# Six of forty hidden-layer chunks formed on ACT, DVE and POOL in another way, and new places for every step

## The chip, the cores and the metric

The kernel runs on the 8 cores of one Trainium2 chip. Each core takes 4 of the 32 sequences and runs the same program on them; nothing passes between cores. The time is the device time of the slowest core, in microseconds (us). The engines of a core are PE (matrix products), DVE and POOL (elementwise work), ACT (activation functions and copies) and SP (which only issues DMAs here). Each runs its own list of instructions in order and waits on semaphores for the others.

## What is computed

For each sequence of 256 tokens with 128 features: a layer norm, attention with 16 heads of 8, and beside it a mixture of 16 experts (the best 2 for each token) with one shared expert, all added to the input.

```python
xn = layernorm(x)
# attention
q, k = rope(xn @ wq.T), rope(xn @ wk.T)            # 16 heads of 8
probs = softmax(q @ k.T / sqrt(8))
attn = (probs @ (xn @ wv.T)) @ wo.T
# experts: hidden size 64 each, one shared expert of 256
gates = softmax(xn @ Wg.T); scores, inds = top_k(gates, 2); scores /= scores.sum()
h = silu(xn @ We_gate.T) * (xn @ We_up.T)
y = sum(scores * take(h @ We_down.T, inds))
y += sigmoid(xn @ Wsg.T) * (silu(xn @ Ws_gate.T) * (xn @ Ws_up.T)) @ Ws_down.T
out = x + attn + y
```

## The kernel before

Each core's 4 sequences are called batches b = 0 to 3. The hidden layer of all experts together is 1280 wide, cut into 10 chunks of 128 rows a batch, so 40 chunks n = 0 to 39. A chunk of 128 rows by 256 tokens is made by a chain over four engines:

- PE, step `up` n (line 439, six products): the gate half and the up half of the chunk, side by side in one of two PSUM banks, `gu_bank[n % 2]`.
- ACT, step `tanh` n (L734): tanh of half the gate half.
- DVE, step `act` n (L868): (tanh + 1) times the gate half, which is twice its silu. Then step `hidden_u` n (L876): that times the up half. Both read the PSUM bank; after `hidden_u` n the bank is free, and `up` n+2 waits for that.
- POOL, step `gated` n (L965): times the weight of the chunk's expert for each token, `gates_b`, into the SBUF tile `hidden`.
- PE, step `down` n (L599): the second layer, summed over 10 chunks in `y_bank`.

Attention runs beside this. `scan` b,s (L518) forms the scores of head s, DVE takes their row maxima (L854), `max` (L527, L702, L860) turns the maxima round and a DMA puts them into two rows of the key and query tiles. `main` b,s (L508) forms the scores again with the maxima subtracted, ACT takes the exponential (L713), `pv` (L543) multiplies by the values, `out`, `outT` and `wo` (L555, L563, L572) end the attention. `scan`, `rope`, `max`, `out` and `wo` share the two banks `v_bank`, `main`, `xnT`, `vg` and the `gates` steps the two banks `a_bank`; a fill waits until the fill two before it has been read. The routing of a batch is seven short steps on DVE, `gating` 0 to 6 (L773 to L812); step 1 holds the pair of operations that write `gap` (L778, L779). `rope` and `parts` (L840, L385, L388, L392, and L693, L696 on ACT) make the query and key rows, which go through DRAM. `warm` steps (L448, 8 products each) are products of zeros that nothing reads. At the start DVE and POOL subtract rounded weights from the weights (`split`, L412), after ACT has rounded them (`round`, L628).

The order on each engine is written out by hand. A table gives each step its place among all steps of that engine, and `placed` sorts them. Nothing moves at run time. So the order is fixed, and a step that waits holds all that stands behind it on its engine.

In the last batch the attention's output is added to the input first (`wo` 3, L913), and the expert sum last (`partial` 3, L889), which writes `result`. In the other batches it is the other way round. `store_out` (L1028) sends `result` out.

## Time and profile before

| | us |
|---|---|
| median of 3 runs (lowest, highest) | 131.79 (131.67, 131.94) |
| the profiled execution | 131.74 |
| its span on the slowest core, 3 | 130.0 |
| spans of all cores | 128.4 to 130.0 |
| busy PE / DVE / ACT / POOL on core 3 | 124.4 / 97.5 / 78.6 / 57.3 |

The span runs from a core's first instruction to its last; 1.7 us of the execution lie around it. Times in rows count from the span's start. A matmul's row is longer than the step to the next one, since products overlap: of a group of products the distance between starts is the cost.

### The profile page before, as it was taken

Reading aid. Unit: us, or ns where it says so; the run is one execution under the profiler, and the core shown is the slowest. Engines: PE = TensorE matmul, PEld = TensorE weight load, DVE = VectorE, ACT = ScalarE, POOL = GpSimd, SP = SyncE. Lnnn points to the kernel's source line nnn. Section 1 sums busy time; section 2 is a strip of 40 time slices with the busy share of each in tenths; the row PEclk is TensorE's granted clock in tenths of the full one; section 3 lists DMA queues with packets and bytes.
Section 4 is the critical chain, followed back from the end, with each engine's and each line's share of the span. In section 5 each row is a group of like instructions: output and inputs, shape, how many; then the busy total and the mean of one; then the engine's idle time right before and its main releaser. Section 6 shows DMA issues by size and latency. Waiting matters only on the chain.

```text
span 130.0 us, 3394 instructions; the slowest of 8 cores (128.4 to 130.0 us)
## 1 busy us (share of the span) xinstructions
PE 124.4 (96%) x1182; PEld 102.3 (79%) x1182; DVE 97.5 (75%) x277; ACT 78.6 (61%) x196; POOL 57.3 (44%) x73
## 2 busy tenths in 40 slices
PE   6999699998999999999999999999999999999991
PEld 4789599997878996697969667978769877978791
DVE  6249999668999999988799898598967184450671
ACT  7954867485434587464576764658465657677420
POOL 6643724779996335922855000000992014340440
DMA  3899622814170690425002370086101940010101
GB/s 63 137 278 305 217 77 67 202 28 120 64 166 21 145 216 10 125 61 165 26 8 72 85 192 28 3 230 137 42 11 45 230 96 0 3 40 8 40 1 40
DMA packets 7233, 12.34 MB, mean 95 GB/s; under 512 B 1147, under 2 KB 5425, under 8 KB 6449
## 3 DMA queue, kind: packets, MB, share of 16 engines
q1 hardware_dynamic: 6880, 12.05, 36.4%
q8 instruction: 9, 0.15, 0.5%
q10 hardware_dynamic: 337, 0.09, 0.3%
q14 instruction: 7, 0.06, 0.2%
HBM read 9.91 MB, written 2.15 MB: 93 GB/s over the span
## 4 chain that ended last, share of the span: by engine, by line
PE 83%; DVE 6%; DMA 5%; SPq 2%; issue 1%; ACT 0%; ACTq 0%
PE gu_bank L439 21%; PE y_bank L599 14%; PE pv_bank L543 12%; PE a_bank L508 12%; PE v_bank L518 11%; DMA xin<-x 5%; PE v_bank L439 4%; PE a_bank L497 3%; PE a_bank L477 1%; PE v_bank L572 1%; PE v_bank L555 1%; PE v_bank L527 1%; DVE act L868 1%; DVE gap L778 1%; PE a_bank L563 1%
## 5 line engine op out<-in xcount | busy, mean ns | idle before, releaser
L713 ACT ACTIVATE probs<-a_bank 128x512 f32<-128x512 f32 x64 | 37.3, 596 | 20.0 <-PE a_bank L508 18.7
L965 POOL TENSOR_TENSOR const<-hidden_u,gates_b 128x256 f32<-128x256 f32 x40 | 28.5, 734 | 41.8 <-DMA gates_b<-gates_dram 28.0
L854 DVE TENSOR_REDUCE neg_max<-v_bank 128x2 f32<-128x512 f32 x64 | 42.5, 685 | 4.0 <-PE v_bank L518 3.3
L439 PE MATMUL gu_bank<-xnT_high,weights_high 128*128 128x256 f32 x80 | 25.5, 318 | 1.2 <-DVE hidden_u L876 1.2
L868 DVE SCALAR_TENSOR_TENSOR act<-tanh,gu_bank 128x256 f32<-128x256 f32 x40 | 16.3, 412 | 13.6 <-ACT tanh L734 13.6
L518 PE MATMUL v_bank<-rows 123*128 123x256 bf16 x128 | 23.9, 274 | 0.4 <-DVE neg_max L854 0.4
L599 PE MATMUL y_bank<-const 128*128 128x128 f32 x160 | 23.6, 276 | 0.0
L508 PE MATMUL a_bank<-rows 125*128 125x256 bf16 x128 | 23.6, 274 | 0.0
L439 PE MATMUL gu_bank<-xnT_low,weights_high 128*128 128x256 f32 x80 | 22.5, 282 | 0.0
L439 PE MATMUL gu_bank<-xnT_high,weights_low 128*128 128x256 f32 x80 | 22.4, 281 | 0.0
L734 ACT ACTIVATE tanh<-gu_bank 128x256 f32<-128x256 f32 x40 | 15.1, 380 | 10.9 <-PE gu_bank L439 9.0
L599 PEld LDWEIGHTS y_bank<-const 128*128 128x128 f32 x160 | 20.5, 191 | 1.2 <-issue 0.8
L439 PEld LDWEIGHTS gu_bank<-xnT_high,weights_high 128*128 128x128 f32 x80 | 15.1, 189 | 2.6 <-issue 2.1
L876 DVE TENSOR_TENSOR hidden_u<-act,gu_bank 128x256 f32<-128x256 f32 x40 | 16.4, 412 | 0.3
L543 PE MATMUL pv_bank<-probs,values 128*18 128x256 f32 x256 | 16.6, 382 | 0.0
L439 PEld LDWEIGHTS gu_bank<-xnT_low,weights_high 128*128 128x128 f32 x80 | 15.2, 190 | 0.0
L439 PEld LDWEIGHTS gu_bank<-xnT_high,weights_low 128*128 128x128 f32 x80 | 15.1, 189 | 0.0
L518 PEld LDWEIGHTS v_bank<-rows 123*128 123x128 bf16 x128 | 10.6, 98 | 4.8 <-DVE neg_max L854 2.9
L508 PEld LDWEIGHTS a_bank<-rows 125*128 125x128 bf16 x128 | 10.4, 98 | 4.0 <-ACT probs L713 1.3
L448 PE MATMUL y_bank<-warm_zeros 128*128 128x256 bf16 x72 | 10.9, 319 | 1.1 <-DVE warm_zeros L817 1.1
L543 PEld LDWEIGHTS pv_bank<-probs,values 128*18 128x18 f32 x256 | 6.2, 97 | 6.4 <-issue 2.2
L448 PEld LDWEIGHTS y_bank<-warm_zeros 128*128 128x128 bf16 x72 | 8.0, 115 | 3.0 <-DVE warm_zeros L817 1.1
(88 smaller groups left out, 156.3 us busy)
## 6 DMA issues: line engine op xcount, KB each, us to landing
gates_b<-gates_dram SPq DMA_DIRECT2D x6, 576.0 KB, 7.5
const<-consts SPq DMA_DIRECT2D x6, 256.0 KB, 7.3
parts_dram<-parts SPq DMA_DIRECT2D x4, 384.0 KB, 2.8
rows<-parts_dram SPq DMA_DIRECT2D x8, 192.0 KB
rows<-parts_dram SPq DMA_DIRECT2D x4, 256.0 KB
const<-consts SPq DMA_DIRECT2D x1, 704.0 KB, 8.8
...
```

The costliest lines, as they stand in the source:

```text
L439: last = mm(dst, w[i], x_parts[j], start=(n == 0), stop=(n == len(PASSES) - 1))
L448: mm(y_bank[:, 0:WARM_COLS], warm_zeros[:, 0:P], warm_zeros[:, :], start=True, stop=True)
L508: last = mm(dst[:, t * S:(t + 1) * S], krows[b % DEPTH][0:MAIN_ROWS, s, t * P:(t + 1) * P], qrows[b % DEPTH][0:MAIN_ROWS, s, :], start=Tru ...
L518: last = mm(dst[:, t * S:(t + 1) * S], qrows[b % DEPTH][0:SCAN_ROWS, s, t * P:(t + 1) * P], krows[b % DEPTH][0:SCAN_ROWS, s, :], start=Tru ...
L543: last = mm(pv_bank[HPAD * g:HPAD * g + SHARE * HCOLS, pack * S:(pack + 1) * S], values[:, b, t, s, :], probs[:, s % PB, t, :], start=(t = ...
L599: last = mm(y_bank[:, t * D:(t + 1) * D], hidden[:, ch, t * P:(t + 1) * P], wd[:, ch, :], start=(ch == 0 and t == 0), stop=(ch == CHUNKS - ...
L713: act_fn(probs[:, s % PB, :, :], src[:, :].rearrange("p (t s) -> p t s", t=T), ACT.Exp, scale=SCALE).then_inc(a_free, 1)
L734: act_fn(tanh[:, n % 2, :], gu_bank[n % 2][:, 0:S], ACT.Tanh, scale=0.5).then_inc(tanh_done, 1)
L854: v.tensor_reduce(neg_max[:, half, at, :], src[:, :].rearrange("p (t k) -> p t k", t=T), AX_X, ALU.max, negate=True).then_inc(v_free, 1)
L868: v.scalar_tensor_tensor(out=act[:, n % 2, :], in0=tanh[:, n % 2, :], scalar=1.0, in1=gu_bank[n % 2][:, 0:S], op0=ALU.add, op1=ALU.mult)\
L876: v.tensor_tensor(hidden_u[:, n % HU, :], act[:, n % 2, :], gu_bank[n % 2][:, S:2 * S], ALU.mult).then_inc(hidden_u_done, 1)
L965: g.tensor_tensor(hidden[:, ch, :], hidden_u[:, n % HU, :], gates_b[b % DEPTH][:, min(ch, PAIRS), :], ALU.mult).then_inc(hidden_done, 1)
```

## The change

The chunks n = 3, 7, 11, 15, 19 and 23 are now called LIGHT, the other 34 PLAIN. In a LIGHT chunk ACT copies the up half out of PSUM after the tanh (`up_copy`, into one of three buffers). POOL multiplies that copy by the expert's weight (`weigh`, into one of two buffers). DVE forms only (tanh + 1) times the gate half and calls that `hidden_u`. POOL's `gated` multiplies the two. So one DVE operation of 128x256 goes, and one on ACT and one on POOL come. `up` n+2 then waits for `hidden_u` n and for `up_copy` n.

Besides this, one of nine `warm` steps goes, the last batch ends as the others do (`partial` 3 before `wo` 3), `store_out` 0 stands behind `send_shift` 3,1 on SP, and all tables of places are new.

```diff
+LIGHT = tuple(range(3, 24, 4))
+PLAIN = tuple(n for n in range(NCH) if n not in LIGHT)
-WARMS = 9
+WARMS = 8
...
-    "warm": (0, 1, 2, 3, 4, 6, 12, 13, 17),
+    "warm": (0, 1, 2, 3, 5, 11, 14, 27),
...
                     if n > 1:
                         pe.wait_ge(hidden_u_done, n - 1)
+                    if n - 2 in LIGHT:
+                        pe.wait_ge(up_copied, LIGHT.index(n - 2) + 1)
...
+                elif name == "up_copy":
+                    (n,) = index
+                    k = LIGHT.index(n)
+                    act_e.wait_ge(gu_filled, n + 1)
+                    if k >= 3:
+                        act_e.wait_ge(weighed, k - 2)
+                    act_fn(up_copy[:, k % 3, :], gu_bank[n % 2][:, S:2 * S], ACT.Copy).then_inc(up_copied, 1)
...
                 elif name == "hidden_u":
                     (n,) = index
-                    dve.wait_ge(act_done, n + 1)
                     if n >= HU:
                         dve.wait_ge(hidden_done, n - HU + 1)
-                    v.tensor_tensor(hidden_u[:, n % HU, :], act[:, n % 2, :], gu_bank[n % 2][:, S:2 * S],
-                                    ALU.mult).then_inc(hidden_u_done, 1)
+                    if n in LIGHT:
+                        dve.wait_ge(tanh_done, n + 1)
+                        dve.wait_ge(up_copied, LIGHT.index(n) + 1)
+                        v.scalar_tensor_tensor(out=hidden_u[:, n % HU, :], in0=tanh[:, n % 2, :], scalar=1.0,
+                                               in1=gu_bank[n % 2][:, 0:S], op0=ALU.add, op1=ALU.mult)\
+                            .then_inc(hidden_u_done, 1)
+                    else:
+                        dve.wait_ge(act_done, PLAIN.index(n) + 1)
+                        v.tensor_tensor(hidden_u[:, n % HU, :], act[:, PLAIN.index(n) % 2, :],
+                                        gu_bank[n % 2][:, S:2 * S], ALU.mult).then_inc(hidden_u_done, 1)
...
+                    if name == "weigh":
+                        k = LIGHT.index(n)
+                        pool.wait_ge(up_copied, k + 1)
+                        if k > 1:
+                            pool.wait_ge(hidden_done, LIGHT[k - 2] + 1)
+                        g.tensor_tensor(up_w[:, k % 2, :], up_copy[:, k % 3, :], weight, ALU.mult).then_inc(weighed, 1)
+                    else:
+                        pool.wait_ge(hidden_u_done, n + 1)
+                        if n in LIGHT:
+                            pool.wait_ge(weighed, LIGHT.index(n) + 1)
+                            weight = up_w[:, LIGHT.index(n) % 2, :]
```

The order on three engines, as the program now has it. DVE at the start, before, from the split of the first piece of weights:

```order
L412 TENSOR_TENSOR weights_low<-const,weights_high 128x512
L773 MAX top<-logits 128x8 x2
L777 MAX_INDEX top_at<-top,logits 128x8 x2
L778 TENSOR_TENSOR gap<-top 128x2
L779 TENSOR_SCALAR gap<-logits 128x2
L763 BN_AGGR moments<-stats 128x2 x2
L840 TENSOR_TENSOR rope_c<-v_bank0,const 128x512
L840 TENSOR_TENSOR rope_s<-v_bank1,const 128x512
L385 TENSOR_TENSOR qk<-rope_c,rope_s 128x512
L868 SCALAR_TENSOR_TENSOR act<-tanh,gu_bank0 128x256
L868 SCALAR_TENSOR_TENSOR act<-tanh,gu_bank1 128x256
L876 TENSOR_TENSOR hidden_u<-act,gu_bank0 128x256
```

and now, from the row behind that split:

```order
L795 MAX top<-logits 128x8 x2
L785 BN_AGGR moments<-stats 128x2 x2
L862 TENSOR_TENSOR rope_c<-v_bank0,const 128x512
L799 MAX_INDEX top_at<-top,logits 128x8 x2
L800 TENSOR_TENSOR gap<-top 128x2
L801 TENSOR_SCALAR gap<-logits 128x2
L862 TENSOR_TENSOR rope_s<-v_bank1,const 128x512
L890 SCALAR_TENSOR_TENSOR act<-tanh,gu_bank0 128x256
L394 TENSOR_TENSOR qk<-rope_c,rope_s 128x512
L906 TENSOR_TENSOR hidden_u<-act,gu_bank0 128x256
L804 CAST top_atf<-top_at 128x4
L890 SCALAR_TENSOR_TENSOR act<-tanh,gu_bank1 128x256
```

The statistics of batch 1's norm (`moments`) and `rope_c` have moved ahead of the search for the best experts and the `gap` pair, the first `act` ahead of `qk`, and the second `act` behind `hidden_u` 0.

POOL at the start, from the second filling of `rows1`, before (the row `weights_low` is the step `split`, two of which are merged at the end):

```order
L948 TENSOR_TENSOR xnT_low<-xnT_full,xnT_high 128x256
L412 TENSOR_TENSOR weights_low<-const,weights_high 128x512
L940 TENSOR_TENSOR rstd<-var_eps,minus_half 128x2
L943 TENSOR_TENSOR centre<-neg_mean,rstd 128x2
L412 TENSOR_TENSOR weights_low<-const,weights_high 128x512
L948 TENSOR_TENSOR xnT_low<-xnT_full,xnT_high 128x256
L412 TENSOR_TENSOR weights_low<-const,weights_high 128x512 x2
```

and now, from the first filling on:

```order
L954 MEMSET rows1 128x2048
L970 TENSOR_TENSOR xnT_low<-xnT_full,xnT_high 128x256
L954 MEMSET rows1 128x2048
L962 TENSOR_TENSOR rstd<-var_eps,minus_half 128x2
L965 TENSOR_TENSOR centre<-neg_mean,rstd 128x2
L421 TENSOR_TENSOR weights_low<-const,weights_high 128x512
L970 TENSOR_TENSOR xnT_low<-xnT_full,xnT_high 128x256
L421 TENSOR_TENSOR weights_low<-const,weights_high 128x512
L394 TENSOR_TENSOR qk<-rope_c,rope_s 128x512
```

The norm's `rstd` and `centre` of batch 1 stand ahead of the first `split`, a step of `parts` (`qk`) between the second and third.

PE at the end, from the last product of `up` 39, before:

```order
L439 MATMUL gu_bank1<-xnT_high,weights_low 128x256
L599 MATMUL y_bank<-const 128x128 x4
L563 MATMUL a_bank1<-const,heads 128x128 x2
L599 MATMUL y_bank<-const 128x128 x4
L572 MATMUL v_bank1<-const,out_t 128x128 x2
L599 MATMUL y_bank<-const 128x128 x4
```

and now, from the last `main`:

```order
L517 MATMUL a_bank0<-rows0 128x256 x2
L552 MATMUL pv_bank<-probs,values 18x256 x16
L610 MATMUL y_bank<-const 128x128 x4
L564 MATMUL v_bank0<-const,heads_t 128x128 x4
L610 MATMUL y_bank<-const 128x128 x8
L572 MATMUL a_bank1<-const,heads 128x128 x2
L610 MATMUL y_bank<-const 128x128 x4
L581 MATMUL v_bank1<-const,out_t 128x128 x2
```

All `up` steps are done earlier, six `down` steps stand between `out` 3 (`v_bank<-const,heads_t`) and the end, and `wo` 3 (`v_bank<-const,out_t`) is PE's last step.

At PE's start four `warm` steps instead of five stand ahead of `xnT` 0. Between `up` 1 and `up` 2 stand now `warm` 5 and `xnT` 1 (before: `warm` 6 and 7), between `up` 2 and `up` 3 `warm` 6 (before: `xnT` 1), and of the steps behind `up` 3 one is a `warm`, as before.

## Rows read from the trace of the kernel before

**Rows 1.** The cores view: each core's span and clock.

```profile
core 0: 129.2 us, clock 1.000
...
core 2: 128.4 us, clock 0.999
core 3: 130.0 us, clock 1.000
...
core 5: 129.0 us, clock 1.000
```

**Rows 2.** The page's busy times: engine, us busy, share of span, instructions.

```profile
PE 124.4 (96%) x1182; PEld 102.3 (79%) x1182; DVE 97.5 (75%) x277; ACT 78.6 (61%) x196; POOL 57.3 (44%) x73
```

**Rows 3.** Timeline of PE at the program's start: start, length, row, [idle before].

```profile
15.83 0.36 PE L439 MATMUL gu_bank<-xnT_high,weights_high 128*128 128x256 f32 x1 [1.21 <-DVE hidden_u L876]
...
16.76 0.37 PE L439 MATMUL gu_bank<-xnT_high,weights_high 128*128 128x256 f32 x1
...
17.55 1.05 PE L448 MATMUL y_bank<-warm_zeros 128*128 128x256 bf16 x8
```

**Rows 4.** Timeline of DVE on core 3, from the second input's landing.

```profile
9.97 0.48 DVE L757 BATCH_NORM_STATS2 stats<-xin 128x6 f32<-128x128 f32 x2 [1.78 <-DMA xin<-x]
...
11.25 0.09 DVE L777 MATCH_VALUE_LOAD top_at<-top,logits 128x8 f32 x1
...
11.56 1.01 DVE L778 TENSOR_TENSOR gap<-top 128x2 f32<-128x2 f32 x1
...
12.56 0.23 DVE L763 BATCH_NORM_AGGREGATE moments<-stats 128x2 f32<-128x6 f32 x2
12.72 0.65 DVE L840 TENSOR_TENSOR rope_c<-v_bank,const 128x512 f32<-128x512 f32 x1
13.30 0.67 DVE L840 TENSOR_TENSOR rope_s<-v_bank,const 128x512 f32<-128x512 f32 x1
14.00 0.69 DVE L385 TENSOR_TENSOR qk<-rope_c,rope_s 128x512 f32<-128x512 f32 x1
14.61 0.74 DVE L868 SCALAR_TENSOR_TENSOR act<-tanh,gu_bank 128x256 f32<-128x256 f32 x2
15.27 0.41 DVE L876 TENSOR_TENSOR hidden_u<-act,gu_bank 128x256 f32<-128x256 f32 x1
```

**Rows 5.** The same on core 2: gap and hidden_u.

```profile
10.98 0.14 DVE L778 TENSOR_TENSOR gap<-top 128x2 f32<-128x2 f32 x1
...
13.83 0.41 DVE L876 TENSOR_TENSOR hidden_u<-act,gu_bank 128x256 f32<-128x256 f32 x1
```

**Rows 6.** Timeline of POOL on core 3 in the same stretch.

```profile
11.46 1.10 POOL L412 TENSOR_TENSOR weights_low<-const,weights_high 128x512 fp32r<-128x512 f32 x1 [1.81 <-ACT weights_high L628]
13.11 0.69 POOL L940 TENSOR_TENSOR rstd<-var_eps,minus_half 128x2 f32<-128x2 f32 x1 [0.56 <-ACT var_eps L675]
13.88 0.19 POOL L943 TENSOR_TENSOR centre<-neg_mean,rstd 128x2 f32<-128x2 f32 x1
14.03 1.61 POOL L412 TENSOR_TENSOR weights_low<-const,weights_high 128x512 fp32r<-128x512 f32 x1
```

**Rows 7.** Groups by line: busy us, mean ns of one, idle before.

```profile
L876 DVE TENSOR_TENSOR hidden_u<-act,gu_bank 128x256 f32<-128x256 f32 x40 | 16.4, 412 | 0.3
L734 ACT ACTIVATE tanh<-gu_bank 128x256 f32<-128x256 f32 x40 | 15.1, 380 | 10.9 <-PE gu_bank L439 9.0
L965 POOL TENSOR_TENSOR const<-hidden_u,gates_b 128x256 f32<-128x256 f32 x40 | 28.5, 734 | 41.8 <-DMA gates_b<-gates_dram 28.0
```

**Rows 8.** Timeline of PE's weight loads: those that waited for the scans.

```profile
31.82 0.11 PEld L518 LDWEIGHTS v_bank<-rows 123*128 123x128 bf16 x2 [0.56 <-DVE neg_max L854]
...
38.66 0.11 PEld L518 LDWEIGHTS v_bank<-rows 123*128 123x128 bf16 x2 [0.20 <-DVE neg_max L854]
```

**Rows 9.** Stretches: busy of PE, PEld, DVE, ACT, POOL, clock, DMA.

```profile
40.00:50.00 10.00, 10.00 (x88) 9.16 (x86) 10.00 (x28) 6.83 (x20) 4.04 (x6) 1.00 0.58 123
```

**Rows 10.** Timeline of DVE at the end.

```profile
127.37 0.42 DVE L889 TENSOR_TENSOR result<-y_bank,partial 128x256 f32<-128x256 f32 x1 [0.47 <-PE y_bank L599]
```

More of the change, by code:

```diff
@@ L192 @@
-    "parts": (9, 13, 17),
-    "partial": (88, 165, 189, 211),
-}
-POOL_COUNTS = {"gated": (NCH,), "split": (SPLITS_ON_POOL,), "pad": (PADS_ON_POOL,), "rstd": (B,), "xnT_low":
-               (B,), "parts": (PARTS_ON_POOL, (0, 2, 4))}
+    "rope": (6, 8, 20, 23, 53, 63, 91, 103),
+    "max": (60, 78, 94, 115, 142, 151, 168, 186),
+    "out": (133, 174, 191, 203),
+    "wo": (185, 199, 202, 205),
+    "scan": (44, 46, 49, 50, 52, 55, 57, 58, 59, 62, 64, 66, 67, 69, 71, 73, 76, 80, 81, 83, 84, 86, 87, 89, 96,
+            99, 100, 102, 105, 106, 108, 111, 112, 113, 118, 119, 121, 124, 126, 127, 129, 131, 134, 135, 136,
+            137, 141, 147, 153, 154, 155, 157, 160, 161, 162, 163, 166, 167, 171, 172, 176, 180, 181, 182),
@@ L197 @@
+    "parts": (10, 16, 19),
+    "partial": (92, 159, 196, 204),
+}
+POOL_COUNTS = {"gated": (NCH,), "weigh": (LIGHT,), "split": (SPLITS_ON_POOL,), "pad": (PADS_ON_POOL,), "rstd":
+               (B,), "xnT_low": (B,), "parts": (PARTS_ON_POOL, (0, 2, 4))}
 POOL_PLACES = {
-    "gated": (12, 15, 16, 17, 20, 21, 22, 24, 25, 28, 32, 33, 34, 35, 36, 38, 39, 40, 42, 44, 45, 46, 47, 48, 49,
-             50, 51, 52, 53, 54, 55, 56, 57, 58, 59, 60, 61, 62, 63, 64),
-    "split": (4, 6, 9, 8),
-    "pad": (2, 0, 18, 23),
@@ L202 @@
-    "rstd": (1, 5, 10, 19),
-    "xnT_low": (3, 7, 26, 27),
-    "parts": (11, 13, 14, 29, 30, 31, 37, 41, 43),
+    "gated": (13, 14, 17, 20, 21, 23, 24, 25, 28, 30, 33, 36, 37, 38, 43, 44, 45, 47, 48, 49, 50, 52, 53, 54, 55,
+             56, 57, 58, 59, 60, 61, 62, 63, 64, 65, 66, 67, 68, 69, 70),
+    "weigh": (18, 22, 31, 39, 41, 51),
+    "split": (5, 7, 9, 12),
+    "pad": (3, 1, 35, 19),
+    "rstd": (0, 4, 11, 27),
+    "xnT_low": (2, 6, 16, 32),
+    "parts": (8, 10, 15, 26, 29, 34, 40, 42, 46),
```

182 lines of the change are left out of this document (85 added, 97 removed).

## Prediction

> **What bounds the kernel now.** First the cores: all run at full clock, and core 3 ends last, 1.6 us behind core 2 [rows 1]. Then the busy times: PE has 124.4 us of work in 130.0 [rows 2]. Its own waits are one of 1.21 us for `hidden_u` at the start [rows 3] and small ones for the row maxima, seen best in the weight loads between 31 and 39 us: four, the first of 0.56 and the last of 0.20 us, 1.24 in all [rows 8]. DVE is full at that time, 10.00 of 10 us between 40 and 50 [rows 9]. From 42 us on I find no wait of PE above 0.1 us, up to its end. So the kernel ends when PE has worked through its list, and the end moves only with (a) the time at which that unbroken run begins, (b) the work that stands in it, (c) the waits between 31 and 42 us, and (d) what follows the last product.
>
> **The begin of the run (a, b).** On core 3 the run begins with `up` 2 at 15.83, which waited for `hidden_u` 0, and `up` 3 starts at 16.76 [rows 3]. DVE is late there for this reason: its `gap` operation, two numbers a partition, starts at 11.56, just behind POOL's `split` (11.46, 1.10 us), and takes 1.01 us, up to that operation's end [rows 4, 6]. On core 2 it starts before POOL's and takes 0.14 us, and `hidden_u` 0 starts at 13.83 in place of 15.27 [rows 4, 5]. Five of the eight cores show such a hold of this pair, and theirs are the five longest spans, 129.2 to 130.0; the other three end at 128.4 to 129.0 [rows 1].
>
> The Trainium skill ("SBUF — State Buffer", section "Who interferes with whom") says that a DVE operation with two SBUF inputs and a GpSimd operation that reads SBUF exclude each other for a whole instruction, whichever starts first. By that rule, the trace agrees: `gap` ended with POOL's operation, and a `split` of POOL that met DVE's `qk` took 1.61 us instead of 1.10 [rows 6]. The rule also makes each `weigh` a chance for one more hold; that is in rival 3, priced from rows.
>
> The new order on DVE changes the geometry. The norm's `moments` follow the maximum search at about 11.2, `rope_c` 0.16 later at 11.3 (12.56 to 12.72 before), the search 0.6 later at 11.9, and `gap` 0.31 behind it at 12.2 [rows 4]. POOL's `rstd` comes 0.55 us after `moments`, so from 11.7 to 12.4, and its first `split` 0.92 us behind `rstd`'s start, at 12.6 [rows 6]. `gap` may be held until 12.4, not by 1.1 us. `rope_s` then starts at 12.6 in place of 13.30, the first `act` 0.6 later at 13.2, `qk` 0.33 later, held by `split` until 13.7, `hidden_u` 0 at 14.2. With its 0.41 us and 0.15 to PE (15.68 to 15.83), `up` 2 starts at 14.75: 1.1 us earlier.
>
> Most of this is not kept. Between `up` 2 and `up` 3 there is now a `warm` step instead of `xnT` 1: 0.79 us of `up` (15.83 to 16.62) and 0.89 of `warm` (17.55 to the next step at 18.44) put `up` 3 at 16.4 against 16.76 [rows 3]. `hidden_u` 1, which `up` 3 waits for too, is done at 15.6 by the same spacing. Behind `up` 3 both lists hold the same work, one `warm` each. The removed `warm` was one of those ahead of the wait, and gives nothing by itself. Sum of (a) and (b): -0.4 us on core 3. On core 2, where nothing was held, the same walk gives `up` 3 some 0.3 us later than now; it has 1.6 us to spare [rows 1].
>
> **The light chunks.** DVE loses six operations of 0.412 us, 2.5 us; ACT gains six copies, nearest the tanh of the same shape, 0.380 each, 2.3 us; POOL gains six products of 0.734, 4.4 us [rows 7]. ACT idles 39% and POOL 56% of the span [rows 2], so I put these at nothing, with this cover: behind `up_copy` on ACT stand exponentials that PE's `a_bank` fills wait for, one fill ahead; the bounds are 0 and, without cover, six times 0.38. The chain that frees a `gu_bank` becomes shorter, by 0.412 - 0.380 or so. `weigh` 11 waits on POOL for the gates of batch 1, and `xnT_low` 3, `gated` 10 and a step of `parts` stand behind it; their readers on PE come some 5 us later, so a late DMA costs nothing up to that. PE is not the engine that gets lighter, so of DVE's 2.5 us only what ends a wait of PE counts: at most (c).
>
> **The waits between 31 and 42 us (c).** Only chunks 3, 7 and 11 are ahead of or in this stretch, and the other moves undo part of it: two `rope` steps of batch 2 are now between the scans of batch 0, 0.6 us of DVE each (12.72 to 13.30) [rows 4]. Stepping through both lists with these durations I get hand-overs of 0.1 to 0.4 us at `rope` 2,0, `max` 0,0, `scan` 0,9 and `scan` 0,10, some 1.2 to 1.5 us in all against 1.24 before. After 42 us DVE falls behind PE nowhere. Term: 0, with bounds -1.2 (all vanish) and +0.5 (my hand-overs doubled where two follow each other).
>
> **The tail (d).** Before, the last product is `down` 39, and `result` starts at 127.37, right behind it [rows 10]. Now `wo` 3 is last. `partial` 3 follows `down` 39, 0.45 us earlier, and takes the same 0.42 us as `result` [rows 10], so it is ready as `wo` 3 ends: 0, within 0.1. `wo` 2 on DVE must wait for the store of `wo` 1, and `out` 3 stands behind it; four `down` steps, 1.8 us of PE, cover that.
>
> **Sum.** 131.74 - 0.4 + 0 + 0 = 131.34 for the profiled execution; the median lies 0.05 above it: 131.4.
>
> **The rivals.**
> 1. PE's list is what it was and the moves cancel: new hand-overs (`gates_b` behind the late `vg` 1, `up` 8 behind the last `split`, the scans) take the 0.4 back. Then 131.6 to 132.0, say 131.75. For it: every engine's total but DVE's is unchanged or larger, and PE is 96% busy [rows 2]. Against it: the hold of 1.01 us on the slowest cores is real and its place goes.
> 2. DVE's relief also takes the waits of 31 to 39 us: 131.4 - 1.0 = 130.4. For it: DVE was full there [rows 9]. Against it: only 3 chunks lie so early, 1.2 us of DVE, and the two `rope` steps take that much.
> 3. Slower: `gap` or the operation behind it, now 1 us later, falls behind the first `split` on POOL again. Then `rope_s` starts at 13.7 and not 12.6, `up` 2 at 15.8, and the `warm` step behind it, no longer filling a wait, puts `up` 3 at 17.5, 0.75 later than before. A hold by a `weigh` of 0.73 us [rows 7] in the stretch where PE waits for DVE (chunks 3 and 7) would cost as much once. One hold in full gives 131.74 + 0.75 = 132.5, half of one 132.1, the middle 132.3. For it: five of eight cores show the hold now. Against it: `split` has moved behind `rstd`. It decides where `split` starts: earlier than DVE's 12.5 on any of the eight cores, a margin of only 0.1 to 0.3 us.
> 4. The copies don't relieve DVE, since ACT comes too late with them and DVE waits as long: that gives rival 1's time.
>
> **How the numbers follow.** Forecast 0.44 (130.9 to 131.55), rival 1 with 4 0.28, rival 2 0.10, rival 3 0.18. This kernel's measurement can tell about 0.2%, 0.26 us, from no change: faster is below 131.53, slower above 132.05. Faster: 0.40 of the forecast, 0.10 of rival 2 and 0.01 of rival 1's fast edge, less what rounds off: 0.49. Slower: rival 3's 0.18 and 0.04 of rival 1: 0.22. Same: 0.29. The range runs from 130.6, which leaves out the fast half of rival 2, to 132.3, which leaves out the slow half of rival 3.
>
> **What would show it.** `gap` on the slowest core at about 12.2 us and under 0.4 us long; `hidden_u` 0 near 14.2, `up` 2 near 14.75, `up` 3 near 16.4; spans of the cores closer together than 1.6 us, the shortest longer than before. DVE some 2.5 us less busy, ACT 2.3 and POOL 4.4 more. PE's waits for row maxima again 1.0 to 1.5 us. `result` within 0.1 us of PE's last product. The forecast is wrong if `up` 3 lies after 16.8 (rival 3), if the weight loads wait under 0.5 us in all between 30 and 42 us (rival 2), or if PE shows waits after 45 us.

## The result, and the profile after

| | before | after |
|---|---|---|
| median of 20 runs (lowest, highest), us | 131.53 (131.17, 132.11) | 132.26 (131.30, 133.29) |
| ratio, 95% interval | | 1.0047 (1.0028 to 1.0066) |
| the profiled execution; slowest core's span | 131.74; 130.0 (core 3) | 132.21; 130.4 (core 4) |
| medians over timed runs of shortest, mean and slowest core | 128.45, 129.27, 129.85 | 128.50, 129.34, 130.40 |

The change makes the kernel 0.47% slower. The forecast was 131.4 and faster; the time lies in the range, on the wrong side. The last row before is from 16 runs that were taken beside a repeat of the changed kernel (e0 below). It says where to look: the slowest core is 0.55 us longer, the mean and the shortest hardly. In the repeat itself the three medians are 128.70, 129.64 and 130.30, so 0.25, 0.37 and 0.45 us above the kernel before: the slowest core loses most, but not alone. In some executions of either kernel the cores of one die get a lower clock and take longer; the ratios leave these out.

The cores view after (span, clock), to set against [rows 1]:

```profile
core 1: 128.4 us, clock 0.998
...
core 3: 129.0 us, clock 0.997
core 4: 130.4 us, clock 1.000
core 5: 128.4 us, clock 1.000
...
core 7: 129.5 us, clock 1.000
```

And the page's busy times, to set against [rows 2]:

```profile
PE 123.6 (95%) x1174; PEld 101.2 (78%) x1174; DVE 98.3 (75%) x271; ACT 80.4 (62%) x202; POOL 60.3 (46%) x79
```

PE has 0.8 us less work (a `warm` is gone), ACT 1.8 and POOL 3.0 more. DVE has six operations less and is not less busy: over eight cores its `act` and `hidden_u` together fell from 33.0 to 30.5 us, and small operations that are held by POOL more often now (`gap`, `gap_one`, `picked`, `top_atf`, `qk`) grew by 2.1.

**The start went as walked.** PE on core 4 (start, length, row, idle before), as in [rows 3]:

```profile
14.12 0.36 PE L448 MATMUL gu_bank<-xnT_high,weights_high 128*128 128x256 f32 x1 [0.67 <-DVE hidden_u L906]
...
15.71 0.36 PE L448 MATMUL gu_bank<-xnT_high,weights_high 128*128 128x256 f32 x1
```

DVE on core 3, as in [rows 4]:

```profile
9.50 0.49 DVE L779 BATCH_NORM_STATS2 stats<-xin 128x6 f32<-128x128 f32 x2 [1.40 <-DMA xin<-x]
...
11.68 0.14 DVE L800 TENSOR_TENSOR gap<-top 128x2 f32<-128x2 f32 x1
...
12.74 1.03 DVE L394 TENSOR_TENSOR qk<-rope_c,rope_s 128x512 f32<-128x512 f32 x1
13.69 0.41 DVE L906 TENSOR_TENSOR hidden_u<-act,gu_bank 128x256 f32<-128x256 f32 x1
```

`gap` is 0.14 or 0.15 us long on all eight cores; `up` 2 begins at 13.7 to 14.3 and `up` 3 at 15.3 to 15.9 (before: 15.36 to 16.76), 0.41 us earlier on the mean core and 0.86 on the latest. Not all of this is the order's. DVE works without a gap from the landing of the second input on (the `stats` row, 9.97 on core 3 before and 9.50 now), and from there `up` 2 comes 4.75 us later and `up` 3 6.34, to 0.02, on all eight cores. Before, `up` 3 came 5.96 us behind that landing on the three cores without a hold and 6.58 to 6.87 on the five with one. The input landed 0.29 us earlier on the mean core of this profile. In the other profiles with this start it landed at 8.7 to 10.1 us, so that part is chance. The order itself gives 0.12 us on the mean core: up to 0.5 on a core that had a hold, and 0.38 lost on one that had none. The tail is even too: PE's last product, `partial` 3, `result`, 0.1 us longer than before.

**What PE waits for now.** The waits view of PE on core 4 (us in total, times, longest):

```profile
PE a_bank L517 <- DMA rows<-shift: 1.3, 2, 0.8
```

Two waits for a DMA, at places where no core waited more than 0.14 us before. The DMA is the one that carries the row maxima, shifted, into the key rows; `main` 0,0 and `main` 2,8 are the first products that read them. PE's timeline on core 4, and the same two products on core 5:

```profile
40.48 0.61 PE L517 MATMUL a_bank<-rows 125*128 125x256 bf16 x4 [0.78 <-DMA rows<-shift]
...
92.25 0.39 PE L517 MATMUL a_bank<-rows 125*128 125x256 bf16 x2 [0.49 <-DMA rows<-shift]
```

```profile
39.55 0.60 PE L517 MATMUL a_bank<-rows 125*128 125x256 bf16 x4
...
90.26 0.38 PE L517 MATMUL a_bank<-rows 125*128 125x256 bf16 x2
```

Core 4 ends 2.1 us behind core 5, and 1.6 of that are these two waits. From here on I give the wait of a step as the distance from the matmul before it, less the shortest distance found between two steps of these kinds (that adds about 0.15 us to the row's idle time). At `main` 0,0: cores 4, 7, 3 waited 0.94, 0.58, 0.25 us; at `main` 2,8: cores 4, 0, 7, 2 waited 0.65, 0.46, 0.24, 0.18; the others nothing. From `up` 3 to the end a core without such waits (core 5) takes 112.68 us; before, all cores took 113.07 to 113.26, but for core 4, which waited at `main` 0,8 (113.68).

**What that adds up to.** Two things account for nearly all of the differences between the cores: the two waits above, and two later hand-overs from DVE, at `scan` 1,9 (up to 0.19 us) and `rope` 3,1 (0.06 on core 5, up to 0.34 on the others). Core 5's 112.68 us, with each core's own waits added, gives the stretch from `up` 3 to the end on all eight cores within 0.14 us: on core 4 1.59 for the DMA and 0.47 for the hand-overs make 114.74, measured 114.71. On the mean core it is 0.41 and 0.33.

**Why they come late.** With times of issue and landing: before, on core 3, the rows for `main` 0,0 landed 1.6 us ahead of it (40.99 and 42.58), and those for `main` 2,8 1.3 us ahead (92.81 and 94.12). Now PE reaches `main` 0,0 at 39.1 to 39.8, and the rows, issued at 36.8 to 37.4, have landed at 38.80 to 40.44, by core. It reaches `main` 2,8 at 90.3 to 91.6, and the rows land at 89.4 to 92.2. The new order of PE has used up the distance. (Before, SP issued its row for `main` 2,8 only at 91.10 on core 3, behind the gate loads' landing, and it landed in 1.7 us.) The DMA itself moves 4 KB. The DMA view of core 5 from 80.8 to 86 us (KB each, median us from issue to landing):

```profile
gates_b<-gates_dram SPq DMA_DIRECT2D x2, 576.0 KB, 6.7
rows<-shift ACTq DMA_DIRECT2D x1, 4.0 KB, 5.0
rows<-shift SPq DMA_DIRECT2D x1, 4.0 KB, 5.5
```

It is issued behind two gate loads of 576 KB that are still under way, and takes 5.0 to 6.8 us by core. At `main` 0,0 it is the row loads of batch 1 that are under way. Stretches of one us on core 4, then on core 5 (busy of PE, PEld, DVE, ACT, POOL, clock, DMA share, GB/s):

```profile
37.00:38.00 1.00, 1.00 (x9) 0.79 (x8) 1.00 (x3) 0.67 (x5) 0.49 (x1) 1.00 0.71 156
38.00:39.00 1.00, 1.00 (x11) 0.88 (x10) 0.81 (x3) 0.00 (x0) 0.00 (x0) 1.00 0.28 66
39.00:40.00 1.00, 0.71 (x7) 0.41 (x5) 1.00 (x4) 0.00 (x0) 0.90 (x1) 1.00 0.69 147
```

```profile
37.00:38.00 1.00, 1.00 (x9) 0.80 (x8) 1.00 (x3) 0.67 (x5) 0.49 (x1) 1.00 0.11 25
38.00:39.00 1.00, 1.00 (x11) 0.88 (x10) 0.81 (x3) 0.00 (x0) 0.00 (x0) 1.00 0.05 8
```

The engines do the same to the hundredth; only the DMA engines differ. On core 5 they are nearly idle from 37 us on, when the shift is issued; on core 4 they run through.

**Theory A**: waits for DMAs, of a length that differs by core and by run, ate the start's gain. Rivals: **B**, the six chunks cost it; **C**, DVE's later hand-overs (0.31 to 0.34 us at `rope` 3,1 on six cores, 0.19 at `scan` 1,9 on four); **E**, PE only waits elsewhere for what it gains at the start.

### The profile page after: what moved, and what is told of

It reads as the page before. It is cut to its first block, busy times and chain, and to the rows that moved or that the text cites. A ratio compares the mean times of both kernels' runs of the same rounds, so it can differ in the third digit from the quotient of the medians.

```text
span 130.4 us, 3399 instructions; the slowest of 8 cores (128.4 to 130.4 us)
## 1 busy us (share of the span) xinstructions
PE 123.6 (95%) x1174; PEld 101.2 (78%) x1174; DVE 98.3 (75%) x271; ACT 80.4 (62%) x202; POOL 60.3 (46%) x79
## 4 chain that ended last, share of the span: by engine, by line
PE 75%; DMA 13%; DVE 7%; issue 2%; SPq 2%; ACT 0%; DVEq 0%
PE gu_bank L448 19%; PE y_bank L610 12%; PE pv_bank L552 11%; PE a_bank L517 10%; PE v_bank L527 9%; DMA rows<-shift 8%; DMA xin<-x 5%; PE a_bank L506 4%; PE v_bank L448 3%; DVE neg_max L876 2%; PE y_bank L457 1%; PE v_bank L564 1%; PE v_bank L581 1%; PE a_bank L486 1%; DVE qk L394 1%
## 5 line engine op out<-in xcount | busy, mean ns | idle before, releaser
L998 POOL TENSOR_TENSOR const<-hidden_u,gates_b 128x256 f32<-128x256 f32 x34 | 24.1, 730 | 37.5 <-DMA gates_b<-gates_dram 19.4
L448 PE MATMUL gu_bank<-xnT_high,weights_high 128*128 128x256 f32 x80 | 25.6, 320 | 0.7 <-DVE hidden_u L906 0.7
L517 PE MATMUL a_bank<-rows 125*128 125x256 bf16 x128 | 22.9, 274 | 1.3 <-DMA rows<-shift 1.3
L527 PE MATMUL v_bank<-rows 123*128 123x256 bf16 x128 | 23.3, 274 | 0.0
L610 PE MATMUL y_bank<-const 128*128 128x128 f32 x160 | 22.9, 275 | 0.0
L747 ACT ACTIVATE tanh<-gu_bank 128x256 f32<-128x256 f32 x40 | 15.1, 380 | 10.9 <-PE gu_bank L448 10.1
L890 DVE SCALAR_TENSOR_TENSOR act<-tanh,gu_bank 128x256 f32<-128x256 f32 x34 | 14.0, 412 | 8.5 <-ACT tanh L747 8.5
L552 PE MATMUL pv_bank<-probs,values 128*18 128x256 f32 x256 | 16.4, 382 | 0.0
L517 PEld LDWEIGHTS a_bank<-rows 125*128 125x128 bf16 x128 | 11.0, 98 | 4.6 <-DMA rows<-shift 1.8
L906 DVE TENSOR_TENSOR hidden_u<-act,gu_bank 128x256 f32<-128x256 f32 x34 | 13.8, 411 | 0.8
L457 PE MATMUL y_bank<-warm_zeros 128*128 128x256 bf16 x64 | 9.5, 310 | 1.1 <-DVE warm_zeros L839 1.1
L457 PEld LDWEIGHTS y_bank<-warm_zeros 128*128 128x128 bf16 x64 | 6.8, 112 | 2.6 <-DVE warm_zeros L839 1.1
```

The source lines that it names most:

```text
L448: last = mm(dst, w[i], x_parts[j], start=(n == 0), stop=(n == len(PASSES) - 1))
L457: mm(y_bank[:, 0:WARM_COLS], warm_zeros[:, 0:P], warm_zeros[:, :], start=True, stop=True)
L517: last = mm(dst[:, t * S:(t + 1) * S], krows[b % DEPTH][0:MAIN_ROWS, s, t * P:(t + 1) * P], qrows[b % DEPTH][0:MAIN_ROWS, s, :], start=Tru ...
L527: last = mm(dst[:, t * S:(t + 1) * S], qrows[b % DEPTH][0:SCAN_ROWS, s, t * P:(t + 1) * P], krows[b % DEPTH][0:SCAN_ROWS, s, :], start=Tru ...
L552: last = mm(pv_bank[HPAD * g:HPAD * g + SHARE * HCOLS, pack * S:(pack + 1) * S], values[:, b, t, s, :], probs[:, s % PB, t, :], start=(t = ...
L610: last = mm(y_bank[:, t * D:(t + 1) * D], hidden[:, ch, t * P:(t + 1) * P], wd[:, ch, :], start=(ch == 0 and t == 0), stop=(ch == CHUNKS - ...
```

## The experiments

Moves are shown as rows of step names; a wait is counted as above. The expectations call PE TensorE, DVE VectorE, ACT ScalarE, POOL GpSimd and SP SyncE.

### e0: the changed kernel again

> The changed kernel itself, once more, on the chip that the next three use. Theory A (TensorE now reaches main 0,0 and main 2,8 before the maxima that those need have come back by DMA, and how late they come differs from core to core and from run to run): 0.3 to 0.7% slower than before again, and the cores that wait for rows<-shift at main 0,0 and main 2,8 are others than in the first profile (there: core 4 by 0.93 and 0.64 us, core 7 by 0.57 and 0.24, core 0 by 0.45, core 3 by 0.24), with waits of 0 to 1 us. Rival B (the six chunks cost the time themselves): the same slowdown, but every core shows it alike, and with it the same waits on the same cores as in the first profile or none.

Ratio 1.0042 (1.0024 to 1.0060). No wait at `main` 0,0 this time; at `main` 2,8 cores 3, 1, 2, 4, 7 waited 0.71, 0.58, 0.48, 0.46, 0.10. The same program waits on other cores and for other times, as A says.

### e1: both mains later

```diff
 PE
-main 0,0  main 0,1  scan 0,12  up 13  main 0,2
+scan 0,12  up 13  main 0,0  main 0,1  main 0,2
-main 2,8  pv 2,0  scan 3,7
+pv 2,0  scan 3,7  main 2,8
```

> The changed kernel with three moves in TensorE's order: scan 0,12 and up 13 ahead of main 0,0, and main 2,8 behind scan 3,7. TensorE does the same work. Theory A (the DMAs of the maxima are waited for): the waits for rows<-shift at main 0,0 and main 2,8 are gone or under 0.2 us on every core, the slowest core is 0.5 to 0.9 us shorter than in the changed kernel, so 0.996 to 1.001 of before. Rival B (the six chunks cost it) and rival C (late hand-overs of VectorE behind 50 us cost it): still 1.003 to 1.006 of before.

Ratio 1.0090 (1.0062 to 1.0117). The DMA waits are gone on all cores, and it is slower: the three mains now follow each other, and the third waits for the exponential of the first. PE on core 0:

```profile
41.62 0.39 PE L517 MATMUL a_bank<-rows 125*128 125x256 bf16 x2 [0.47 <-ACT probs L724]
```

That is 0.64 us on every core, with 0.13 at `scan` 0,12 and 0.19 at `main` 2,10. The spans are 129.5 to 130.3, close together and long. The number missed, since I had looked at what stood ahead of the moved step and not at what now followed it. It decides nothing between A and B; e9 does the clean half.

### e2 and e7: the six chunks alone, in the order of before

e2 takes one `act` from DVE, puts `up_copy` behind the `tanh` and `weigh` ahead of the `gated` of each of the six chunks; all else as before. e7 is e2 with one move:

```diff
 POOL
-weigh 7  gated 7  gated 8  xnT_low 2
+xnT_low 2  weigh 7  gated 7  gated 8
```

> The kernel before, its orders, its last batch and its nine warming groups kept, with the six chunks done in the new way: on VectorE each loses its first operation, ScalarE copies right behind the tanh of the chunk, GpSimd weighs right ahead of the chunk's own product. Theory A (the new order of the mains is what costs, the six chunks nothing, since VectorE ends few waits of TensorE): 0.998 to 1.002 of before. Rival B (the chunks cost): 1.003 or more, with waits of TensorE for gu_bank or hidden. Rival D (VectorE's relief takes the hand-overs of 31 to 39 us away): 0.993 to 0.997, with those waits shorter by 0.5 us or more.

> The kernel before with the six chunks in the new way, as in e2, and with one move on GpSimd: xnT_low 2 ahead of the weighing of chunk 7. In e2 all cores waited 1.05 to 1.09 us at rope 2,0 where before waits 0.17, and the chain of waits went there through GpSimd's weighing (0.69 us) and xnT_low 2. Theory H (in e2 the weighing cost what it did because it stood in GpSimd's queue ahead of xnT_low 2, and for nothing else on that stretch): the wait at rope 2,0 is under 0.3 us, the mean core is 0.8 us shorter than in e2, 0.999 to 1.005 of before, with what is left at down 20. Rival B (the chunks cost wherever they stand): 1.007 or more.

e2: 1.0097 (1.0083 to 1.0112). All cores wait 1.05 to 1.09 us at `rope` 2,0, where before they waited 0.17. The chain of waits of e2, core 3:

```profile
36.92 1.75 POOL rows L962
38.67 0.69 POOL up_w L996
...
39.52 1.15 POOL const L1006 x2
40.67 0.20 issue
40.87 0.73 POOL xnT_low L978
```

The `weigh` (`up_w`) pushes `xnT_low` 2 back on a POOL that was not idle there, and PE waits for that. In e7, POOL on core 3:

```profile
38.94 0.72 POOL L978 TENSOR_TENSOR xnT_low<-xnT_full,xnT_high 128x256 fp32r<-128x256 f32 x1
39.62 0.73 POOL L996 TENSOR_TENSOR up_w<-up_copy,gates_b 128x256 f32<-128x256 f32 x1
```

The wait is 0.17 again and the ratio 1.0021 (1.0004 to 1.0038). So theory H of the expectation (the `weigh` costs by its place alone) holds, and the six chunks are about neutral in the order of before: what they cost in e2 was their place in POOL's queue.

### e3: the changed kernel without the six chunks

The orders of the change, but `act` n back ahead of `hidden_u` n, without `up_copy` and `weigh`.

> The changed kernel with its new orders, eight warming groups and new last batch, but all chunks done in the old way: no copy on ScalarE, no weighing on GpSimd, two operations on VectorE for each chunk. Theory A: as slow as the changed kernel or slower, 1.003 to 1.010 of before, with the waits for rows<-shift still there and VectorE's hand-overs behind 31 us longer by up to 6 times 0.38 us on the way. Rival B (the chunks cost it): 0.996 to 1.001 of before.

1.0152 (1.0126 to 1.0178). PE on core 6:

```profile
38.97 0.39 PE L527 MATMUL v_bank<-rows 123*128 123x256 bf16 x2 [0.34 <-DVE neg_max L876]
```

Waits of 0.51 us at `scan` 0,10, 0.30 at `scan` 2,1 and 0.20 at `scan` 2,11 are new on all cores, each behind a chunk that DVE forms in two operations again. The expectation's upper end was 1.010. **Rival B falls**: in the new order the chunks save 1.1%. Without them DVE falls behind PE at two more places after 42 us; with them still at `scan` 1,9 and `rope` 3,1.

### e4: the start alone, on the kernel before

```diff
 DVE
-gating 0,1  norm 1,1  rope 0,0
+norm 1,1  rope 0,0  gating 0,1
 POOL
-split 1  rstd 1
+rstd 1  split 1
```

> The kernel before with three moves at the start and nothing else: on VectorE the second half of norm 1 and rope 0,0 go ahead of gating 0,1 (the gap), and on GpSimd rstd 1 goes ahead of split 1. Theory A (the changed kernel's gain at the start is real, and it was given back by waits for the DMAs of the maxima, which this kernel does not have): the gap is held on no core, up 2 begins at 14.2 to 14.9 us on all cores instead of 14.39 to 15.83, the slowest core is 0.5 to 1.0 us shorter, 0.992 to 0.997 of before. Rival E (what is gained at the start is waited away at 30 to 41 us, where TensorE waits for VectorE and GpSimd, whatever comes after): waits there grow by 0.5 us or more, 0.998 to 1.002.

**0.9968 (0.9954 to 0.9981)**: faster than both kernels. Cores view and DVE on core 3:

```profile
core 2: 128.8 us, clock 1.000
core 3: 129.3 us, clock 1.000
...
core 5: 129.4 us, clock 1.000
```

```profile
11.56 0.14 DVE L778 TENSOR_TENSOR gap<-top 128x2 f32<-128x2 f32 x1
...
12.41 1.62 DVE L385 TENSOR_TENSOR qk<-rope_c,rope_s 128x512 f32<-128x512 f32 x1
...
14.62 0.41 DVE L876 TENSOR_TENSOR hidden_u<-act,gu_bank 128x256 f32<-128x256 f32 x1
```

`gap` is held nowhere; instead `qk` is, by POOL's `split`, which costs part of it, so `up` 2 begins at 14.67 to 15.42, later than the 14.9 expected at most. All waits behind 30 us are those of before, within 0.01 us, but on single cores: core 4's at `main` 0,8, which no core has here, and 0.13 us at `main` 2,8 on two cores (before: 0.14 on one). The spread of the cores falls from 0.48 to 0.23 us (standard deviation) and the slowest from 129.8 to 129.4. So a start that is earlier on the slow cores does reach the end: rival E falls here. The mean core gains only 0.16 us over the timed runs, and the shortest is 0.3 longer.

### e5: the shift ahead of the gate loads

```diff
 SP
-load_gates 2  send_shift 2,1
+send_shift 2,1  load_gates 2
```

> The changed kernel with one move on SyncE: send_shift 2,1 (row 1) ahead of load_gates 2, whose two loads it then delays by about 3 us. Theory A (the shift lands late because the gate loads of 80.6 to 82.7 us are still under way): both rows of shift 2,1 land within 2 to 3 us of their issue instead of 5.0 to 7.0, no core waits at main 2,8, the slowest core is 0.3 to 0.6 us shorter than in the changed kernel, 0.998 to 1.002 of before. Rival F (the gate loads are then what is late): the waits move to down 20 or to the products of batch 2 on GpSimd, at 0.5 us or more, and the time stays at 1.003 to 1.008. Rival G (the landing is slow for another traffic): still 5 to 7 us to land, no change.

1.0363 (1.0317 to 1.0409). The DMA view of core 5, 84 to 87 us:

```profile
gates_b<-gates_dram SPq DMA_DIRECT2D x2, 576.0 KB, 6.5
rows<-shift ACTq DMA_DIRECT2D x1, 4.0 KB, 1.7
rows<-shift SPq DMA_DIRECT2D x1, 4.0 KB, 1.7
```

1.66 to 1.72 us on every core instead of 5.0 to 6.8, and no wait at `main` 2,8: the gate loads are what held the shift. But the gates land 2.6 to 5.4 us later by core, which is rival F, and far dearer than its 0.5 us. PE on core 4, `down` 20, then that core's stretch:

```profile
95.94 1.05 PE L610 MATMUL y_bank<-const 128*128 128x128 f32 x4 [2.54 <-POOL const L998]
```

```profile
95.00:100.00 5.00, 4.06 (x28) 2.13 (x29) 0.69 (x1) 0.60 (x1) 4.93 (x8) 0.66 0.01 3
```

The wait is 1.4 to 2.9 us by core. On cores 3 and 4 the granted clock fell behind it (1.2 GHz for part of the stretch, mean 0.66), which makes their spans 134.2; on core 0, which waited 2.85 us, it stayed at 1.00. The Trainium skill ("DMA: Bandwidth & Descriptors", section "Queues, rings and completion order") says that a transfer's semaphore is written only behind all earlier writes of the same DMA engine, across its queues. By that rule, the trace agrees, ACT's row is held by SP's gate loads as well: on core 4 of the changed kernel both landed at 91.63, and on the other cores ACT's row landed 0.03 to 1.0 us ahead of the second load.

### e8: and without the warm group at 25.6

> The changed kernel with the move of e5 and without the warming group of 25.6 to 26.5 us (eight matmuls, 0.89 us, that stand in an unbroken row of TensorE's work). Theory A (TensorE is bound by its own work there, so less of it is less time): 0.6 to 0.9 us shorter than e5 on every core, 0.992 to 0.997 of before. Rival E (VectorE, GpSimd and the DMAs of the maxima bound the stretch of 28 to 42 us, so what TensorE saves it waits away): the waits at rope 2,0, max 0,0 and main 0,0 grow by 0.5 us or more together, and the time is that of e5 within 0.2%.

1.0342 (1.0305 to 1.0380), e5's time: of the 0.89 us all is waited away on six cores, at `up` 8 (0.24), `scan` 0,0 (up to 0.5), `scan` 0,3 and 0,4 (0.1 to 0.3); two cores, 2 and 5, keep 0.5 us of it up to `rope` 2,0. What they keep can't show in the time, since all cores then wait 2.3 to 2.8 us at `down` 20. Rival E is right for this stretch: between 25 and 33 us DVE bounds the new order, and the `warm` stands in a wait that would be there anyway.

### e9: only `main` 2,8 later

> The changed kernel with one move of TensorE's order: main 2,8 behind pv 2,0 and scan 3,7, 1.5 us later; the pair at main 0,0 stays as it is. Theory A: no core waits at main 2,8 (0.1 to 0.7 us on half of the cores in two profiles of the changed kernel), main 2,10 waits 0.19 us on every core as in e1 (its probabilities come later), and the slowest core is 0.2 to 0.5 us shorter: 1.000 to 1.003 of before. What e1 lost besides, 0.64 us on every core at main 0,2, is not there. Rival C (late hand-overs of VectorE and the weighing, not the DMAs, set the slowest core): 1.004 to 1.006, as the changed kernel.

1.0031 (1.0012 to 1.0050). No core waits at `main` 2,8; `main` 2,10 waits 0.19. It is 0.1% or so less than the changed kernel, as A expects, but the intervals overlap, and two thirds of the loss stay. The slowest core, 4, waits 0.59 us at `scan` 1,8 and 0.43 at `rope` 3,1. The cause is a third DMA. POOL on core 4:

```profile
48.79 0.73 POOL L988 TENSOR_TENSOR up_w<-up_copy,gates_b 128x256 f32<-128x256 f32 x1 [1.83 <-DMA gates_b<-gates_dram]
...
51.96 1.82 POOL L954 MEMSET rows<- 128x2048 f32 x1
```

and DVE there, then on core 0:

```profile
52.42 1.37 DVE L808 TENSOR_SCALAR gap_one<-gap_exp 128x4 f32<-128x4 f32 x1
...
53.93 0.68 DVE L862 TENSOR_TENSOR rope_c<-v_bank,const 128x512 f32<-128x512 f32 x1
```

```profile
52.13 0.18 DVE L808 TENSOR_SCALAR gap_one<-gap_exp 128x4 f32<-128x4 f32 x1
```

`weigh` 11 is the first on POOL to need batch 1's gates. They landed at 48.72 on this core and at 46.2 to 47.9 on the others; the memset behind it slides under DVE's `gap_one`, which is held until the memset ends.

### e12 and e13: the whole changed start on the order of before

Each engine's steps up to `up` 3, `hidden_u` 1, `tanh` 1 and `xnT_low` 1 in the changed order, the rest in that of before; e13 with the six chunks.

> The kernel before with the changed kernel's start alone: each engine's steps up to up 3, hidden_u 1, tanh 1 and xnT_low 1 in the changed order, everything behind in the order of before, eight warming groups instead of nine; all chunks in the old way. Theory A (the gain of the start is real and reaches the end where no DMA is waited for): up 3 at 15.3 to 16.0 us on all cores (before 15.36 to 16.76), the slowest core 0.6 to 1.0 us shorter than in before, 0.992 to 0.996. Rival E (TensorE arrives early at the hand-overs of 25 to 42 us and waits there): those waits grow by 0.4 us or more, 0.997 to 1.000. A third way (main 2,8 now comes before its shift): new waits there, up to 0.5 us on single cores.

> e12 with the six chunks in the new way and xnT_low 2 ahead of the weighing: the changed kernel's start and chunks with the order of before behind. Theory A with H: e12's ratio times 1.000 to 1.002. Rival D (VectorE bounds the stretch of 25 to 42 us once the start is short, so its relief shows there): 0.2% or more under e12. If it falls to 0.993 or less, chunks and start belong together, and only the order of the mains and the DMAs ate the change's gain.

1.0053 (1.0036 to 1.0070) and 1.0055 (1.0036 to 1.0075). `up` 3 of e12 begins at 15.6 to 16.1, but `up` 4 waits 0.7 us on every core, and `up` 5 0.3 more in e12: the cut left `split` 2 behind on POOL, and it met DVE's `gates`. POOL, then DVE, on core 3 of e12:

```profile
18.16 1.09 POOL L412 TENSOR_TENSOR weights_low<-const,weights_high 128x512 fp32r<-128x512 f32 x1
```

```profile
18.21 1.07 DVE L801 TENSOR_SCALAR gates<-gap_rec 128x4 f32<-128x4 f32 x1
```

In e4 the same `gates` takes 0.16 us. My cut made the hold, so the two say nothing on the changed start as such, only that one hold of 1 us ahead of a wait of PE costs more than the start gives. e11 (e7 and e4 together) is the clean sum:

> The kernel before with both: the six chunks in the new way with xnT_low 2 ahead of the weighing (e7), and the gap later at the start (e4). Theory A with H (the chunks are worth nothing on the way of TensorE in the order of before, the start is worth what e4 got): the ratio of e7 (1.002) times that of e4 (0.997), 0.997 to 1.001, with waits at down 20 on single cores. Rival D (with the start mended, VectorE's relief shows): under 0.995.

0.9996 (0.9981 to 1.0012), within the range, and 0.3% above e4: three cores wait 0.14 to 0.34 us at `down` 20, where the weighing and the late gates meet.

### e14, e15, e16: the two other DMAs

```diff
 POOL (e14, on top of e9)
-weigh 11  xnT_low 3  gated 10  parts 2,4  pad 4
+pad 4  weigh 11  xnT_low 3  gated 10  parts 2,4
 PE (e15, on top of e14)
-main 0,0  main 0,1  scan 0,12
+scan 0,12  main 0,0  main 0,1
 SP (e16, on the changed kernel)
-load_gates 1  send_shift 0,1
+send_shift 0,1  load_gates 1
```

> e9 with one move on GpSimd: pad 4 (a memset of 1.8 us that waits for nothing) ahead of the weighing of chunk 11, which waits for the gates of batch 1, instead of behind it. Theory J (gate loads that land late push the memset onto VectorE's gap operations): gap_one takes under 0.3 us on every core (e9: 0.17 to 1.37, core 4 worst), the wait at scan 1,8 (0.59 on core 4) is gone everywhere and that at rope 3,1 under 0.2 us, the slowest core is 0.1 to 0.4 us shorter than in e9: 0.999 to 1.002 of before. Rival: the weighing, now up to 1.2 us later, holds GpSimd's chunk products and xnT_low 3 instead, and new waits of TensorE at vg 3, scan 2 or down 10 keep the time at 1.003 or more.

> e14 with scan 0,12 ahead of main 0,0, which then begins 0.23 us later. Theory A: the waits at main 0,0, which 7 of 32 cores had in four profiles of kernels with the changed order up to there, shrink by 0.23 us where they occur, and nothing else changes: e14's ratio or up to 0.001 less. Rival: what e1 showed at main 0,2 (0.64 us on all cores) comes back in part, up to 0.2 us on every core: e14's ratio plus 0.0015.

> The changed kernel with load_gates 1 behind send_shift 0,1 on SyncE, so that the gate loads of batch 1 are issued at about 47 us instead of 37.9. Theory A (the gate loads are what stretches the landing of shift 0,0 from 1.75 to up to 3.2 us): shift 0,0 lands within 2.05 us on all cores and no core waits at main 0,0. If the landing still varies up to 3 us, it is something else. The gates then land at 54 to 58 us, GpSimd's weighing of chunk 11 waits until then, and the time is 1 to 6 us longer for that reason.

e14: 1.0044 (1.0023 to 1.0066). `gap_one` takes 0.17 to 0.19 us on all cores and nothing waits at `scan` 1,8, so the mechanism of the expectation's theory J is right. But `rope` 3,1 still waits 0.34, and `scan` 2,0 now waits up to 0.77. PE on core 3:

```profile
63.37 0.39 PE L527 MATMUL v_bank<-rows 123*128 123x256 bf16 x2 [0.60 <-DMA rows<-parts_dram]
```

The `parts` behind the weighing feed the row loads of batch 2, and those are late by as much. The rival's direction, at another place than it named. e15: 1.0051 (1.0030 to 1.0073), no better; one core waited 0.67 at `main` 0,0. (That expectation counts 7 of 32 cores with a wait there; it is 9.) e16, one execution, 140.69 us: the shift for `main` 0,0 still took up to 2.54 us, on cores 5, 6 and 7. So batch 1's gate loads are not what makes the landing vary; whether they lengthen it from 2.54 to the 3.21 of the changed kernel, one execution can't tell. Core 7 and core 3 (landed in 2.5 and 1.9 us):

```profile
38.00:39.00 1.00, 1.00 (x11) 0.88 (x10) 0.81 (x2) 0.21 (x2) 0.00 (x0) 1.00 0.26 71
```

```profile
38.00:39.00 1.00, 1.00 (x9) 0.88 (x10) 0.81 (x3) 0.43 (x4) 0.03 (x1) 1.00 0.01 1
```

What goes with a late landing is that the row loads of batch 1 run on past 38 us. That is read from traces; moving those loads was not tried.

**What rival C is.** The traces show it without another run. Behind `gap_one` of batch 1 DVE has `picked`, and in e14 POOL's product begins beside it. DVE and POOL on core 3 of e14, then DVE on core 0 of e9:

```profile
53.04 0.82 DVE L810 TENSOR_TENSOR picked<-const,top_atf 128x64 f32<-128x64 f32 x1
...
53.06 1.42 POOL L998 TENSOR_TENSOR const<-hidden_u,gates_b 128x256 f32<-128x256 f32 x2
```

```profile
52.20 0.22 DVE L810 TENSOR_TENSOR picked<-const,top_atf 128x64 f32<-128x64 f32 x1
```

`picked` takes 0.82 or 0.83 us on all eight cores of e14, and `rope` 3,1 waits 0.33 to 0.35 us and `scan` 1,9 0.16 to 0.19. On the three cores (core 5 of the changed kernel, 2 of e0, 0 of e9) where both operations take 0.22 us or less, `rope` 3,1 waits 0.06 and `scan` 1,9 nothing. Over the 72 cores in nine profiles of the new order both waits grow with the time from `gap_one`'s start to the end of that little chain, 0.43 to 1.5 us. So the late hand-overs come from DVE being held by POOL. The chunks are not needed for it: in e3 `gap_one` is held instead, 0.65 us on seven cores, and `rope` 3,1 waits 0.33 or 0.34 there. No run takes this hold away on all cores.

### e17 and e18: more of the start, on e4

```diff
 DVE (e17, on top of e4)
-parts 0,0  act 0  act 1  hidden_u 0
+act 0  parts 0,0  hidden_u 0  act 1
 PE (e18, on top of e17)
-warm 8
```

> e4 with two more moves on VectorE, as the changed kernel has them: act 0 ahead of parts 0,0 (qk) and hidden_u 0 ahead of act 1. In e4 on core 3 qk was held for 1.62 us, then came two act (0.74) and hidden_u 0 at 14.62. Theory A: act 0 (0.33) fills part of the hold and act 1 (0.33) stands behind, up 2 begins 0.5 to 0.7 us earlier, at 14.1 to 14.9, where nothing later waits for it up 3 too, and the slowest core ends 0.3 to 0.6 us before e4's: 0.992 to 0.995 of before. Rival E: TensorE waits at up 3, up 4 or the scans of 30 us for what VectorE does later, and the time is e4's, 0.996 to 0.998.

> e17 without the last warming group, eight matmuls that take 0.89 us behind up 3. If TensorE's list bounds 17 to 30 us: 0.6 to 0.9 us less than e17, 0.987 to 0.990 of before. If VectorE bounds it (as e8 showed for the changed order, where 0.89 us less work gave some 0.2 us): within 0.2 us of e17, with new waits at rope 1,0, up 4 or up 6 of 0.6 us or more together.

0.9974 (0.9960 to 0.9989) and 0.9970 (0.9958 to 0.9981): e4's time. `up` 2 begins at 13.8 to 14.9, 0.6 us earlier than in e4 on the mean core, and `up` 3 only 0.16. In e18, PE on core 3:

```profile
17.73 0.39 PE L439 MATMUL v_bank<-xnT_high,weights_high 128*128 128x256 f32 x1 [0.31 <-POOL xnT_low L948]
```

0.57 us at `rope` 1,0 and 0.17 at `up` 5, on all cores, take 0.74 of the 0.89 us. So past e4 the start is bounded by the norm of the second half on ACT and POOL, and rival E is right from there on.

## Why the prediction was wrong

- **What bounds the kernel**: right. PE has 123.6 us of work in 130.4, and the end moves with its waits.
- **The begin of the run (a, b)**: right in mechanism and in size. `gap` 0.14 us long and not held. Counted from the second input's landing, the walk has `up` 2 at 4.78 us and `up` 3 at 6.43; measured 4.75 and 6.34. The times themselves came earlier (14.12 for 14.75, 15.71 for 16.4) since the input landed at 9.37 on core 4 and not at core 3's 9.97; that is luck. That the removed `warm` gives nothing by itself was not tried: e8 and e18 take out other groups. In e17, which keeps it, `up` 2 comes 5.3 to 5.6 us behind the landing on three cores.
- **The light chunks at nothing**: right as a sum only in the order of before (e7: +0.2%, its interval 0.0 to 0.4). That "POOL idles 56%" hides a `weigh` was wrong as a reason: at one place it cost 0.9 us on every core (e2). And in the new order they save 1.1% (e3), which the bound "at most (c)" did not allow. ACT got 1.8 us more work for 2.3, POOL 3.0 for 4.4, and DVE none less for 2.5, since its small operations took 2.1 us longer, held by POOL.
- **The waits between 31 and 42 us (c)**: 0 for the hand-overs, about right (0.47, 0.24 and 0.18 us at `rope` 2,0, `max` 0,0, `rope` 2,1, 0.9 in all against 1.2 before by the same measure). **Here is the step that failed**: the term counted only DVE's hand-overs and took "after 42 us DVE falls behind PE nowhere" for "PE waits for nothing". The move of `main` 0,0 (42.58 to 39.5) and `main` 2,8 (94.12 to 90.3) ahead of the landing of their DMA had no price. It was 0 to 0.94 and 0 to 0.71 us a core, 1.59 in all on the slowest core of the profile. The sentence on DVE was wrong too: POOL holds it at batch 1's `gap_one` and `picked`, and PE waits up to 0.53 us for it at `scan` 1,9 and `rope` 3,1. And the sentence on the cover of `weigh` 11 ("a late DMA costs nothing") missed POOL's memset behind it, 0.6 us on a core of e9.
- **The rivals**: the time is rival 3's number, 132.3, by luck: the holds that it priced, of `gap` at the start and by a `weigh`, are not what the rows show. A hold of the same kind did come, 40 us later, by the memset or `gated`. Rival 1's hand-overs did not grow either. None said that a DMA becomes what PE waits for, so the 0.22 for slower had the wrong reason.
- **The signs named**: "wrong if PE shows waits after 45 us" was the right alarm. "Spans closer together than 1.6 us, the shortest longer" missed: they lie 2.0 us apart, and the shortest is as short.

In the one profiled execution the loss divides as above. By the same addition I estimate what that execution would have taken, with 1.8 us around the span: without the DMA waits the slowest core is core 2 at 129.0, so 130.8 us; with the hand-overs of rival C gone as well, the latest `up` 3 (15.90) and core 5's 112.68 make 130.4, which was rival 2's time. No run shows either. e9 takes away one of the three waits and gets 0.1%, less than its interval; in e14 the third trades places with a fourth, and the hold of `picked` stays; for `main` 0,0 no version without the wait and without another was found. So open is how the 0.47% of the timed runs divides between the DMA waits and the holds, and that the time comes back when both go.
